# Inverse norms of keys and queries: one GpSimd power in place of seven small VectorE operations

**Trace summary.** The page is one execution under the profiler, slowest core; times in us unless marked ns, Lnnn a source line. Parts: engine busy times, 40 slices in busy tenths (PEclk is TensorE's granted clock), DMA queues, the critical chain, the costliest instruction groups (busy, mean ns, idle before and its releaser), DMA issues.

```text
span 274.7 us, 7631 instructions; the slowest of 8 cores (272.3 to 274.7 us)
## 1 busy us (share of the span) xinstructions
PE 255.2 (93%) x2626; PEld 176.1 (64%) x2626; DVE 232.1 (84%) x585; ACT 192.5 (70%) x354; POOL 162.9 (59%) x182
## 2 busy tenths in 40 slices
PE   7969799999999999999999999999999999998685
PEld 7626477567667567567567577577577577567564
DVE  5498998898899899899899899899899899797624
ACT  6566568767768768768768768768768767677532
POOL 6469656368368468468468468468468467358000
PEclk9998999999999999999999999999999999999999
DMA  6932552712741731742722642722732722402300
GB/s 147 305 118 54 132 166 61 212 57 48 172 130 33 185 118 31 168 149 47 189 99 51 154 145 52 189 90 58 161 130 58 200 75 58 98 4 64 75 10 10
DMA packets 18038, 29.56 MB, mean 108 GB/s; under 512 B 3024, under 2 KB 5328, under 8 KB 18000
## 3 DMA queue, kind: packets, MB, share of 16 engines
q1 hardware_dynamic: 17712, 28.95, 39.5%
q10 hardware_dynamic: 288, 0.13, 0.2%
HBM read 17.14 MB, written 0.13 MB: 63 GB/s over the span
## 4 chain that ended last, share of the span: by engine, by line
PE 58%; DVE 12%; issue 6%; ACT 5%; POOL 3%; ACTq 0%; DVEq 0%; POOLq 0%
PE proj L1324 21%; PE turn L1310 12%; PE mix L1403 8%; PE ffn L1425 7%; PE score L1371 4%; PE score L1358 2%; ACT gate L636 2%; DVE gate L951 2%; POOL rcos L436 1%; DVE hT L977 1%; POOL qkr L443 1%; DVE root L816 1%; DVE peak L879 1%; PE stats L1434 1%; ACT L630 1%
## 5 line engine op out<-in xcount | busy, mean ns | idle before, releaser
L1324 PE MATMUL proj<-wqkv,x_attn 128*128 128x512 f32 x144 | 79.6, 639 | 3.3 <-ACT sq L560 1.3
L436 POOL TENSOR_TENSOR rcos<-rcos,rsin 128x512 f32<-128x512 f32 x24 | 30.5, 1271 | 28.3 <-DVE rsin L857 21.3
L452 POOL TENSOR_TENSOR rsin<-q_raw,tables 128x512 f32<-128x512 f32 x24 | 30.5, 1271 | 25.4 <-ACT q_raw L567 25.4
L459 POOL TENSOR_TENSOR rcos<-rcos,rsin 128x512 f32<-128x512 f32 x24 | 30.5, 1272 | 14.3 <-DVE root_h L820 11.3
L848 DVE TENSOR_TENSOR rcos<-proj,tables 128x512 f32<-128x512 f32 x48 | 33.0, 688 | 6.0 <-ACT sq L560 3.0
L560 ACT ACTIVATE sq<-proj 128x512 f32<-128x512 f32 x48 | 28.0, 598 | 11.7 <-PE proj L1324 7.2
L1324 PEld LDWEIGHTS proj<-wqkv,x_attn 128*128 128x128 f32 x144 | 22.8, 197 | 14.8 <-issue 10.5
L1310 PE MATMUL turn<-ident,qkr 128*128 128x128 f32 x192 | 30.5, 282 | 1.5 <-ACT qT L599 0.4
L1403 PEld LDWEIGHTS mix<-v,pT 128*32 128x32 f32 x768 | 19.8, 109 | 18.6 <-issue 9.4
L834 DVE TENSOR_REDUCE ssum<-sq 128x16 f32<-128x1024 f32 x24 | 29.2, 1217 | 3.0 <-ACT sq L560 2.7
L466 POOL TENSOR_TENSOR qkr<-rcos,rnorm 128x512 f32<-128x512 f32 x24 | 25.0, 1043 | 10.5 <-issue 8.4
(11 more groups left out here) (118 smaller groups left out, 479.4 us busy)
## 6 DMA issues: line engine op xcount, KB each, us to landing
wqkv<-in_Wqkv_dram SPq DMA_DIRECT2D x36, 256.0 KB, 4.6
v<-vn SPq DMA_DIRECT2D x72, 128.0 KB, 2.4
wo<-in_Wo_dram SPq DMA_DIRECT2D x12, 256.0 KB, 4.6
v<-vn SPq DMA_DIRECT2D x36, 64.0 KB, 2.0
w<-in_W_dram SPq DMA_DIRECT2D x6, 342.0 KB, 4.5
w<-in_W_dram SPq DMA_DIRECT2D x6, 192.0 KB, 4.5
rotary<-in_rotary_dram SPq DMA_DIRECT2D x2, 160.0 KB, 6.0
rotary<-in_rotary_dram SPq DMA_DIRECT2D x2, 128.0 KB, 5.0
```

The lines of the kernel that those rows point to most:

```text
L436: nc.gpsimd.tensor_tensor(rcos[:, h, K], rcos[:, h, K], rsin[:, h, K], ALU.add).then_inc(k_added[h], 1)
L452: nc.gpsimd.tensor_tensor(halves(rsin[:, h, Q]), halves(q_raw[:, h])[:, :, ::-1, :], rotary_table(u, Q, 1), ALU.mult).then_inc(q_rotated_s ...
L459: nc.gpsimd.tensor_tensor(rcos[:, h, Q], rcos[:, h, Q], rsin[:, h, Q], ALU.add).then_inc(q_added[h], 1)
L1324: nc.tensor.matmul(proj_bank[h if i == V else i][:, :], x_attn[:, tokens(u)], wqkv[:, layer(u) % 2, h, i], start=True, stop=True).then_inc ...
```

**Timings so far.**

- time of the kernel, median of 3 runs: 277.31 us (276.36 to 277.7)
- span of the profiled execution, slowest core (7): 274.7 us; the cores took 272.3 to 274.7 us
- granted TensorE clock, by core: 0.994 to 1.000
- busy: TensorE matmul, VectorE, ScalarE, GpSimd: 255.2, 232.1, 192.5, 162.9 us
- chain that ended last: TensorE 58%, VectorE 12%, issue 6%, ScalarE 5%, GpSimd 3%
- one step of the root on VectorE (L818, 128x16), median: 176 ns

**Computes.**

```python
def l2norm(t):
    return t / jnp.maximum(jnp.linalg.norm(t, axis=-1, keepdims=True), 1e-12)

def attn_layer(x, Wqkv, qs, ksc, Wo):
    qkv = x @ Wqkv
    q, k, v = jnp.split(qkv, 3, -1)          # then split into heads
    q = l2norm(q) * qs
    k = l2norm(k) * ksc
    q = q * cos * scale + rotate_half(q) * sin * scale
    k = k * cos * inv + rotate_half(k) * sin * inv
    out = local_attention(q, k, v)
    return out @ Wo
```

**Patch.** VectorE keeps the sum of squares and the floor. The seven steps behind the floor and their three buffers go; GpSimd computes the floored sums to the power -0.5 in one 128x16 operation, ahead of the first product that uses them. The order of all else is kept. The root's step semaphore becomes two, one for the floored sums and one for the inverse norms, and `minus_half` is 16 columns wide instead of 2.

```diff
@@ buffers
-        root = sb("root", [P, 2, 2 * CHEADS])
-        root_h = sb("root_h", [P, 2, 2 * CHEADS])
-        root_p = sb("root_p", [P, 2, 2 * CHEADS])
-        minus_half = sb("minus_half", [P, TILES])
+        minus_half = sb("minus_half", [P, 2 * CHEADS])
@@ GpSimd: norm_keys, and norm_queries alike
-                    pool.wait_ge(root_step[h], (u + 1) * ROOT_STEPS)
+                    pool.wait_ge(rnorm_ready[h], u + 1)
@@ GpSimd
+            def inverse_norms(u, h):
+                if live(u):
+                    pool.wait_ge(floored_ready[h], u + 1)
+                    wait_unit_before(pool, q_ready[h], u)
+                    wait_unit_before(pool, k_ready[h], u)
+                    nc.gpsimd.tensor_tensor(rnorm[:, h], floored[:, h], minus_half[:, :], ALU.pow).then_inc(rnorm_ready[h], 1)
@@ GpSimd, the order in the middle of the kernel
             for s in range(3, 11):
                 rotate_queries(s - 1, 0)
                 add_queries(s - 1, 0)
+                inverse_norms(s - 1, 0)
                 norm_keys(s - 1, 0)
                 rotate_queries(s - 1, 1)
                 add_queries(s - 1, 1)
                 norm_queries(s - 1, 0)
                 inverse_root(s - 2)
+                inverse_norms(s - 1, 1)
                 norm_queries(s - 1, 1)
                 add_keys(s - 1, 1)
                 norm_keys(s - 1, 1)
@@ VectorE
-            def inverse_norms(u, h, steps):
-
-                if not live(u):
-                    return
-                for k in steps:
-                    if k == 0:
-                        dve.wait_ge(summed[h], u + 1)
-                        wait_unit_before(dve, q_ready[h], u)
-                        wait_unit_before(dve, k_ready[h], u)
-                        nc.vector.tensor_scalar(floored[:, h], ssum[:, h], NORM_FLOOR, None,
-                                                ALU.max).then_inc(root_step[h], 1)
-                    else:
-                        dve.wait_ge(root_step[h], u * ROOT_STEPS + k)
-                        root_step_of(k, floored[:, h], root[:, h], root_h[:, h], root_p[:, h],
-                                     rnorm[:, h]).then_inc(root_step[h], 1)
+            def floor_sums(u, h):
+
+                if live(u):
+                    dve.wait_ge(summed[h], u + 1)
+                    wait_unit_before(dve, rnorm_ready[h], u)
+                    nc.vector.tensor_scalar(floored[:, h], ssum[:, h], NORM_FLOOR, None,
+                                            ALU.max).then_inc(floored_ready[h], 1)
@@ VectorE, the order in the middle of the kernel
-                inverse_norms(s, 0, (0, 1))
+                floor_sums(s, 0)
                 reciprocals(s - 1, 1)
-                inverse_norms(s, 0, (2,))
                 rotate_cos(s, 0, Q)
-                inverse_norms(s, 0, (3,))
                 normalise(s - 1, 1)
                 rotate_cos(s, 1, K)
-                inverse_norms(s, 0, (4, 5, 6, 7))
                 rotate_sin(s, 1)
                 rotate_cos(s, 1, Q)
                 add_attention(s - 1)
                 sum_squares(s, 1)
-                inverse_norms(s, 1, (0,))
+                floor_sums(s, 1)
                 scale_channels(s - 1)
                 variance_eps(s - 1)
-                inverse_norms(s, 1, (1, 2, 3, 4, 5))
                 add_folded(s - 1, 1)
-                inverse_norms(s, 1, (6, 7))
                 spread_out(s - 1)
```

More of the change, by code:

```diff
@@ L42 @@
 V2_POOL, V2_EARLY = 3, 1
[L45 to L48, removed]
 VEC = {}
@@ L225, in layers_kernel @@
             pairs("k_rotated_cos q_rotated_cos"), *pairs("k_rotated_sin q_copied q_rotated_sin q_added"))
-        root_step, k_added, k_ready, q_ready, vn_ready = pairs("root_step k_added k_ready q_ready vn_ready")
+        floored_ready, rnorm_ready, k_added, k_ready, q_ready, vn_ready = pairs(
+            "floored_ready rnorm_ready k_added k_ready q_ready vn_ready")
         v_spread, = pairs("v_spread")
@@ L490, in _ @@
             rotate_queries(0, 1)
+            inverse_norms(0, 0)
             norm_keys(0, 0)
@@ L493, in _ @@
             add_queries(0, 1)
+            inverse_norms(0, 1)
             norm_queries(0, 1)
@@ L502, in _ @@
             rotate_queries(1, 1)
+            inverse_norms(1, 0)
             norm_queries(1, 0)
@@ L506, in _ @@
             inverse_root(0)
+            inverse_norms(1, 1)
             norm_queries(1, 1)
@@ L527, in _ @@
             add_queries(10, 0)
+            inverse_norms(10, 0)
             norm_keys(10, 0)
@@ L532, in _ @@
             inverse_root(9)
+            inverse_norms(10, 1)
             norm_queries(10, 1)
@@ L540, in _ @@
             add_queries(11, 1)
+            inverse_norms(11, 0)
             norm_keys(11, 0)
@@ L543, in _ @@
             inverse_root(10)
+            inverse_norms(11, 1)
             norm_queries(11, 1)
@@ L812, in _ @@
         def _(dve):
[L813 to L827, removed]
             def sum_squares(u, h):
@@ L832, in sum_squares @@
                         dve.wait_ge(squared[i][h], u + 1)
-                    wait_unit_before(dve, root_step[h], u * ROOT_STEPS)
+                    wait_unit_before(dve, floored_ready[h], u)
                     nc.vector.tensor_reduce(ssum[:, h], sq[:, h].rearrange("p i (h d) -> p (i h) d", d=DIM_HEAD), AX.X,
@@ L1066, in _ @@
             rotate_sin(0, 1)
-            inverse_norms(0, 0, (0, 1, 2, 3, 4))
+            floor_sums(0, 0)
             sum_squares(0, 1)
[L1069 to L1075, removed]
+            floor_sums(0, 1)
             rotate_cos(0, 1, Q)
-            inverse_norms(0, 1, (4, 5))
             rotate_cos(1, 0, K)
-            inverse_norms(0, 1, (6, 7))
             rotate_sin(1, 0)
@@ L1092, in _ @@
             normalise(0, 0)
-            inverse_norms(1, 0, (0,))
+            floor_sums(1, 0)
             rotate_sin(1, 1)
-            inverse_norms(1, 0, (1, 2))
             denominators(0, 1)
             first_added()
-            inverse_norms(1, 0, (3, 4))
             reciprocals(0, 1)
-            inverse_norms(1, 0, (5, 6))
             rotate_cos(1, 1, K)
             normalise(0, 1)
-            inverse_norms(1, 0, (7,))
             rotate_cos(1, 1, Q)
@@ L1106, in _ @@
             add_attention(0)
-            inverse_norms(1, 1, (0,))
+            floor_sums(1, 1)
             scale_channels(0)
             variance_eps(0)
-            inverse_norms(1, 1, (1, 2, 3, 4))
             add_folded(0, 1)
-            inverse_norms(1, 1, (5,))
             spread_out(0)
-            inverse_norms(1, 1, (6,))
             scale_gates(0)
-            inverse_norms(1, 1, (7,))
             scale_values(0)
@@ L1133, in _ @@
             denominators(1, 1)
-            inverse_norms(2, 0, (0, 1))
+            floor_sums(2, 0)
             reciprocals(1, 1)
-            inverse_norms(2, 0, (2,))
             rotate_cos(2, 0, Q)
-            inverse_norms(2, 0, (3,))
             normalise(1, 1)
             rotate_cos(2, 1, K)
-            inverse_norms(2, 0, (4, 5, 6, 7))
             rotate_sin(2, 1)
@@ L1145, in _ @@
             sum_squares(2, 1)
-            inverse_norms(2, 1, (0,))
+            floor_sums(2, 1)
             scale_channels(1)
             variance_eps(1)
-            inverse_norms(2, 1, (1, 2, 3, 4, 5, 6, 7))
             spread_out(1)
@@ L1209, in _ @@
             denominators(9, 1)
-            inverse_norms(10, 0, (0,))
+            floor_sums(10, 0)
             reciprocals(9, 1)
-            inverse_norms(10, 0, (1,))
             rotate_cos(10, 0, Q)
-            inverse_norms(10, 0, (2,))
             normalise(9, 1)
             rotate_cos(10, 1, K)
-            inverse_norms(10, 0, (3, 4, 5, 6, 7))
             rotate_sin(10, 1)
@@ L1221, in _ @@
             sum_squares(10, 1)
-            inverse_norms(10, 1, (0,))
+            floor_sums(10, 1)
             scale_channels(9)
             variance_eps(9)
-            inverse_norms(10, 1, (1, 2, 3))
             add_folded(9, 1)
-            inverse_norms(10, 1, (4, 5, 6))
             spread_out(9)
-            inverse_norms(10, 1, (7,))
             scale_gates(9)
@@ L1250, in _ @@
             denominators(10, 1)
-            inverse_norms(11, 0, (0,))
+            floor_sums(11, 0)
             reciprocals(10, 1)
-            inverse_norms(11, 0, (1, 2))
             normalise(10, 1)
             rotate_cos(11, 1, Q)
-            inverse_norms(11, 0, (3,))
             sum_squares(11, 1)
[L1258 to L1266, removed]
+            floor_sums(11, 1)
             add_attention(10)
-            inverse_norms(11, 1, (5,))
             scale_channels(10)
-            inverse_norms(11, 1, (6,))
             variance_eps(10)
-            inverse_norms(11, 1, (7,))
             add_up(10)
```

**Forecast.** TensorE, busy 93% of the span, sets the pace, with GpSimd's run next behind it. At P = 1.8 us that run grows 1.5 us per unit, about +16 us over eleven units, taken as 15: 292 us, range 272 to 340.

**After the run.** The kernel now needs 21.0% more time.

The changed kernel takes 335.87 us (median of 4 runs, 334.46 to 348.49) against 276.9 us for the kernel before on the same chip: a ratio of 1.210, 95% interval 1.206 to 1.215, or 59 us more. Two of these runs (335.6 and 348.49 us), in which the cores of one die were slower at a lower clock than the others, are not in the ratio; the other two average 335.3 us.

The account below looks back on a forecast made before the run.

Parts of the forecast that it names:

- Where the change acts: GpSimd's run of work, next behind TensorE; once per unit it leads, from half 1's key multiplication into TensorE's turning.
- its waits of 0.8 and 0.9 us: GpSimd gaps the powers fill: 0.8 us before half 0's key multiplication, 0.9 us behind the layer norm's small power.
- 0.4 us by which VectorE hands over the cosine part sooner: Queries' cosine part reaches GpSimd about 0.4 us sooner, since two root steps ahead of it go.
- 2P - 2.1 us per unit: Shift of GpSimd's run per unit: 2P - 0.8 - 0.9 - 0.4, which is +1.5 us at P = 1.8.
- P: Price of one 128x16 power on GpSimd, the open point, taken as 1.8 us.
- break-even of 1.05 us: The P at which GpSimd's run per unit neither lengthens nor shortens.
- a price paid once: Most of the one-column power's cost on GpSimd paid once per operation: P near 0.6 us.
- a price paid for every column: The power's roughly 0.4 us for one column on GpSimd paid for each column: P about 6 us.
- its eleven units: Units over which GpSimd's +1.5 us each was counted, giving about +16 us.
- its upper end: 340 us, the top of the forecast range, standing for P near 3.9 us.
- The relief of VectorE: Seven of eight small VectorE steps per half go, near 3 us per unit; feeding TensorE sooner absorbs some loss.
- The forecast's best case: P near 0.6 us: GpSimd's run 0.9 us shorter, TensorE uses 0.3 to 0.4 us per unit; 273.5 us; faster 0.28.

**Why the direction was right and the size was wrong.**

The forecast was a slower kernel, 292 us; it took 335.9 us.

**The main cause: the power is paid by the column, and it lies in a closed loop of every unit.** One 128x16 power takes 2.91 us on GpSimd, 24 of them 69.8 us. With a multiplication of the same shape at the same places (0.22 us; it leaves the inverse norms out) the kernel took 277.4 us, against 276.9 us before and 335.9 us with the power. With 8 columns (1.65 us; the norms of the queries are left out) it took 295.3 us. In a unit GpSimd's run of work ends in the turning of the last keys, TensorE goes on to the next projections, ScalarE and VectorE take these over, and GpSimd's run starts anew. At the full clock this loop takes 18.6 us plus both powers (24.4 us with powers of 2.91 us, 21.9 us with powers of 1.65 us). The unit took 20.5 us before, so by this sum, an estimate, the powers lengthen it once one of them takes more than 0.97 us.

**Where the change acts was read rightly.** The prediction named GpSimd's run behind TensorE, its waits of 0.8 and 0.9 us that a power may fill, and 0.4 us by which VectorE hands over the cosine part sooner: 2P - 2.1 us per unit. P stands for the time of one power. Measured at the full clock it is 24.39 - 20.51 = 3.9 us per unit at P = 2.91, or 2P - 1.9. Of the 0.4 us, 0.3 us are seen at VectorE: from the start of its sum of the softmax denominators, ahead of the two dropped steps, to that of the cosine product of the queries it took 1.18 us before, 0.88 us with the powers and 0.89 us with the multiplication. A break-even of 1.05 us was forecast, and the measured units give 0.97 us.

**The term that was mis-sized is P.** It was taken as 1.8 us, between a price paid once (0.6 us) and a price paid for every column (6 us). It is 2.91 us. The split of the one-column power was the mistake: of its 0.56 us, 0.40 are paid once and 0.16 by the column, and the bound "if it were paid for every column" had put 0.4 us there. With P = 2.91 the forecast's own sum is 3.7 us per unit and 41 us over its eleven units, 318 us instead of 292; with 3.9 us and all twelve units it is 47 us, and the kernel at nearly full clock took 324.5 us, 47 us more than before. The stated range of 272 to 340 us does hold 335.9 us, but its upper end stood for a power of 3.9 us at full clock, which no run shows: that the time fell inside it is luck in part.

**A term was left out: TensorE's clock.** The forecast counted waits only. Before, TensorE was busy 93% of the span and its granted clock was 0.994 to 1.000. With the power it waited 51 us for GpSimd's products, the clock fell to 0.93 to 0.95 over the span (the eight cores of the profiled execution), and a pair of projections that takes 1.02 us at 2.4 GHz took 1.91 us at 1.2 GHz. These slow matmuls lie in the loop: on one core of the changed kernel the units at a granted clock of 1.00 took 24.4 us and those at 0.93 took 24.8 to 26.0 us. With TensorE kept busy on constants during the waits of units 2 to 9 the clock was 0.97 to 0.98 and the kernel took 324.5 us: about 11 us of the 59. The Trainium skill, "TensorE: Matmul & The Clock Gate", Part 1, says that the throttled clock is the default and that activity releases it; the trace agrees, as useless matmuls raised the granted clock from 60 to 276 us from 0.91 to 1.00 (the slowest core of each kernel) and made the kernel faster.

**The relief of VectorE, counted as a small absorption, is worth nothing.** With the multiplication in the power's place, VectorE's busy time is 204.8 us instead of 232.1 us, 2.3 us less per unit where 3 us were forecast, and the kernel takes 277.4 us instead of 276.9. The forecast's best case, 273.5 us with a cheap power, was therefore too good even for an operation of 0.22 us. That TensorE's own work holds the unit at 20.5 us is the likeliest reason; that the floored sums can wait for GpSimd (below) may add to it, and the two were not told apart.

**The rival that fell.** The small power of the layer norm now stands behind the power of half 0, so a late feed-forward part could have been the cause. With the power in half 0 alone the kernel took 303.9 us, with the power in half 1 alone, behind the small one, 309.8 us: 27 and 33 us, together about the 59. TensorE waited for the small power 1.1 us in the whole kernel before, 0.6 us in the changed one, and 1.1 us with the power in half 0 alone. Half 1 costs more along with a clock that dips (0.93 to 0.95 against 0.97 to 0.99). In units at the full clock it costs no more: there a unit takes 22.5 us with the power in half 1 and 22.4 us with the power in half 0.

**What to carry to other kernels.**

A one-column power on GpSimd says little of a wide one: time it at two widths before 176 ns steps of VectorE are traded for it, since here 16 columns cost 2.9 us against 7 steps of about 0.2 us. Moving work from an engine that is 84% busy to one that is 59% busy gains nothing if the second one's work is a link of the loop and the first one's isn't: write down the loop of a unit as constant plus the new term, and compare it with the pace of the bound engine (here 18.6 us + 2P against 20.5 us). When a new wait falls on TensorE, add what the clock takes: here about 11 us on top of 47.

**What the runs showed of the hardware that was not expected.**

**GpSimd's power.** On 128 partitions it takes 0.40 us + 0.157 us per column (0.56, 1.65, 2.91 us for 1, 8, 16 columns). The addition of 128x512 takes 1.27 us, 2.5 ns per column, so a column of the power costs some 60 times that. The Trainium skill, "GPSIMD Engine Reference", section 3.1, gives 4497 ns for an addition of 2048 columns, 2.2 ns a column; the additions of this trace agree roughly, overhead included. A power can't be priced by that figure, as the three widths show.

**A small VectorE operation can last as long as GpSimd's.** The floor of the 128x16 sums (each sum is raised to at least a tiny number) takes 0.17 us as a rule (median 172 ns in the kernel before) and up to 1.14 us in the changed kernel. VectorE's and GpSimd's timelines there:

```profile
118.34 1.14 DVE L858 TENSOR_SCALAR floored<-ssum 128x16 f32<-128x16 f32 x1
```

```profile
118.18 1.27 POOL L444 TENSOR_TENSOR rsin<-q_raw,tables 128x512 f32<-128x512 f32 x1
```

The floor started 0.16 us after GpSimd's operation and ended 0.03 us after it (119.48 and 119.45 us). In the kernel with the multiplication it took 0.88 us beside GpSimd's product of queries and ended 0.03 us after that:

```profile
123.88 0.88 DVE L858 TENSOR_SCALAR floored<-ssum 128x16 f32<-128x16 f32 x1
```

```profile
123.69 1.04 POOL L458 TENSOR_TENSOR qkr<-rcos,rnorm 128x512 f32<-128x512 f32 x1
```

Floors with no such neighbour are in the same kernel. Those of half 0 in nine units of the middle each began while GpSimd was idle and took 0.17 us; those of half 1 began beside the same GpSimd product and took 1.13 or 1.14 us, in all nine. One floor fell inside a power and took its usual time:

```profile
41.38 2.92 POOL L466 TENSOR_TENSOR rnorm<-floored,minus_half 128x16 f32<-128x16 f32 x1
43.74 0.17 DVE L858 TENSOR_SCALAR floored<-ssum 128x16 f32<-128x16 f32 x1
```

The Trainium skill, "SBUF — State Buffer", section "SBUF: two separate sides", states that VectorE, in a mode that uses two ports or with two inputs in SBUF, and GpSimd share one pair of ports, and that whichever operation starts first holds it to its end. The floors beside GpSimd's products agree with it (1.14 us and 0.88 us, each ending 0.03 us after the neighbour). The floor inside the power does not: it began 2.4 us after the power and ended 0.4 us before it, so this power did not hold VectorE off to its end. That the floor ran in such a mode, and that the ports are the reason, no run shows.
